# The last layer norm of a graph network: blocks of rows taken in turns of seven and shared between VectorE and ScalarE

**Profile.** One profiled execution on the slowest core, in us unless ns is written; L12 is line 12 of the kernel. 1 busy time (PEld: TensorE's weight loads), 2 busy tenths in 40 slices (PEclk: granted clock), 3 DMA queues, 4 the chain that ended last, 5 costly groups with the idle time before them and its releaser, 6 DMA issues. The chain is left out here.

```text
span 5886.7 us, 90032 instructions
## 1 busy us (share of the span) xinstructions
PE 4431.2 (75%) x15674; PEld 2855.0 (48%) x15674; DVE 4502.7 (76%) x10491; ACT 2474.0 (42%) x5619; POOL 4020.0 (68%) x3908
## 2 busy tenths in 40 slices
PE   9978788887778877289999979966666666666662
PEld 5555555555555554266666644434334343433341
DVE  7969999999999987778888879955555555555557
ACT  2233443433434333277777747732222222222223
POOL 0057777777777776488888835567777777777772
PEclk9988888888888888699999989977777777777776
DMA  7779999999999998077777723355555566555654
GB/s 243 234 233 318 317 317 315 320 307 311 314 309 318 315 328 273 0 237 238 238 234 237 237 77 102 97 153 166 165 163 165 165 166 165 164 165 163 165 165 140
DMA packets 616263, 1286.12 MB, mean 218 GB/s; under 512 B 97960, under 2 KB 199816, under 8 KB 615390
## 3 DMA queue, kind: packets, MB, share of 16 engines
q0 software_dynamic: 199136, 621.61, 35.8%
q1 hardware_dynamic: 345405, 541.38, 27.9%
q10 hardware_dynamic: 71170, 117.38, 6.6%
HBM read 989.96 MB, written 290.03 MB: 217 GB/s over the span
## 5 line engine op out<-in xcount | busy, mean ns | idle before, releaser
L1678 POOL DMA_INDIRECT t_rows<-xj_rows,other x1540 | 1471.5, 956 | 485.5 <-issue 456.9
L1793 PE MATMUL ps_xsum<-t_rows,t_att 128*128 x3328 | 1243.1, 528 | 698.3 <-DVE t_att L1746 698.2
L1793 PEld LDWEIGHTS ps_xsum<-t_rows,t_att 128*128 128x128 f32 x3328 | 754.5, 253 | 1187.9 <-issue 887.7
L1746 DVE SCALAR_TENSOR_TENSOR t_att<-iota,local,t_att 128x128 f32<-128x128 f32 x1664 | 578.9, 348 | 914.2 <-ACT t_att L1712 909.7
L1712 ACT ACTIVATE t_att<-t_att,t_rows 128x128 f32<-128x128 f32 x1664 | 531.2, 389 | 1398.3 <-SPq L1659 1385.9
L943 PE MATMUL ps_q<-node_tab,hot 128*128 x3328 | 1061.8, 474 | 1.1 <-DVE s_prod L914 0.6
L804 POOL DMA_INDIRECT s_rows<-kv_rows,other x782 | 744.9, 953 | 261.3 <-issue 225.3
L804 POOL DMA_INDIRECT s_rows<-vk_rows,other x782 | 743.7, 951 | 238.7 <-issue 238.7
L1295 PE MATMUL ps_sum<-a_terms,a_hot 128*128 x3328 | 830.7, 393 | 70.2 <-DVE node_tab L1273 44.5
L943 PEld LDWEIGHTS ps_q<-node_tab,hot 128*128 128x128 f32 x3328 | 735.6, 232 | 275.2 <-DVE s_prod L914 109.0
L1223 POOL TENSOR_TENSOR a_terms<-a_terms,score 128x1040 f32<-128x1040 f32 x391 | 748.6, 1929 | 141.0 <-DMA a_terms<-v_edges 127.8
(11 more groups left out here) (272 smaller groups left out, 4218.2 us busy)
## 6 DMA issues: line engine op xcount, KB each, us to landing
v_edges<-s_rows SPq DMA_DIRECT2D x782, 260.0 KB, 4.3
a_terms<-v_edges SPq DMA_DIRECT2D x391, 520.0 KB, 4.3
t_att<-a_rows ACTq DMA_DIRECT2D x416, 256.0 KB, 3.4
t_rows<-xj_rows SPq DMA_DIRECT2D x3072, 1.0 KB
kv_rows<-kv_out SPq DMA_DIRECT2D x97, 260.0 KB, 2.2
vk_rows<-kv_out SPq DMA_DIRECT2D x194, 130.0 KB, 2.2
t_rows<-xj_rows,other POOLq DMA_INDIRECT x1540
n_v<-kv_rows SPq DMA_DIRECT2D x97, 130.0 KB, 2.7
```

The source lines that it names most:

```text
L1678: pool.indirect_dma_start(out=rows[:, at:at + XW], out_offset=None, in_=t["xj_rows"], in_offset=bass.IndirectOffsetOnAxis(ap=t["other1"][: ...
L1746: dve.scalar_tensor_tensor(w, t["iota"][:, :], t["local1"][:, g * U + k:g * U + k + 1], w, ALU.is_equal, ALU.mult)\
L1793: nc.tensor.matmul(ps_sum[g % 4][:, k, :], att[g % ATT_RING][:, k, :], xj[k], start=True, stop=True)\
```

**Old kernel.**

- median of 3 runs: 5890.64 us (5889.65 to 5892.05)
- the profiled execution's own time: 5888.46 us
- its span in the trace: 5886.7 us
- busy over the span: VectorE, ScalarE: 4502.7 us (76%), 2474.0 us (42%)
- VectorE, from 5812 to 5882 us: busy 70.00 of 70.00 us, 364 instructions
- ScalarE, the same stretch: busy 26.48 us, 91 instructions
- DMA engines, the same stretch: share 0.49, 169 GB/s
- a store of `finish`, from issue to landing: 1.7 us (median)
- issue of one such store on SyncE: 0.333 us (median)

**Reference program.**

```python
def _layernorm(x, axis=-1, eps=1e-05):
    m = jnp.mean(x, axis=axis, keepdims=True)
    v = jnp.var(x, axis=axis, keepdims=True)
    return (x - m) / jnp.sqrt(v + eps)
...
def reference(x, src, dst, edge_type_64, ...):
    ...
    edge_index = jnp.stack([src, dst])
    x = _layernorm(x + _L0_gnn_ref(x, edge_index, edge_type_64, ...), axis=-1)
    x = _layernorm(x + _L1_gnn_ref(x, edge_index, ...), axis=-1)
    return x
```

**Patch.** Only `finish` is changed. The 98 blocks are taken in 14 turns of seven. Statistics, means and variances stay one instruction per block on VectorE, but are issued as seven statistics and then seven aggregations. Root and reciprocal are taken once a turn, on 128 x 7 numbers. A new VectorE instruction once a turn makes the shift, minus the mean times the reciprocal, for ScalarE, which normalises blocks 1, 3, 5 and 6 of a turn with `activation(Identity, scale, bias)`; VectorE normalises blocks 0, 2 and 4 as before. Normalisation of a turn is done a turn later than its statistics. SyncE issues all 98 stores, in the order of the blocks. The normalised rows have three buffers of seven blocks.

```diff
--- before.py
+++ after.py
@@ -1801,73 +1801,87 @@
             return ctx.enter_context(nc.semaphore(name))
 
         tab = t["node_tab"]
-        y = [ctx.enter_context(nc.sbuf_tensor(f"f_y{u}", [P, D], fp32)) for u in range(8)]
-        small = [ctx.enter_context(nc.sbuf_tensor(f"f_small{u}", [P, 16], fp32)) for u in range(8)]
+        W = 7
+        turns = NB // W
+        assert NB % W == 0
+        y = [ctx.enter_context(nc.sbuf_tensor(f"f_y{u}", [P, W, D], fp32)) for u in range(3)]
+        spreads = [ctx.enter_context(nc.sbuf_tensor(f"f_spreads{u}", [P, W, 6], fp32)) for u in range(2)]
+        moments = [ctx.enter_context(nc.sbuf_tensor(f"f_moments{u}", [P, W, 2], fp32)) for u in range(2)]
+        roots = [ctx.enter_context(nc.sbuf_tensor(f"f_roots{u}", [P, W], fp32)) for u in range(2)]
+        scales = [ctx.enter_context(nc.sbuf_tensor(f"f_scales{u}", [P, W], fp32)) for u in range(2)]
+        shifts = [ctx.enter_context(nc.sbuf_tensor(f"f_shifts{u}", [P, W], fp32)) for u in range(2)]
         eps, eps_set = ctx.enter_context(nc.sbuf_tensor("f_eps", [P, 1], fp32)), sem("f_eps_set")
-        stored = [sem(f"f_stored{u}") for u in range(8)]
-        spread, var_ready, std_ready, over_ready, normed = (sem(f"f_{n}") for n in ("spread", "var", "std", "over", "normed"))
+        stored = [sem(f"f_stored{u}") for u in range(3)]
+        spread, var_ready, std_ready, over_ready, shifted = (sem(f"f_{n}") for n in ("spread", "var", "std", "over", "shifted"))
+        normed_dve, normed_act = sem("f_normed_dve"), sem("f_normed_act")
+        by_dve, by_act = (0, 2, 4), (1, 3, 5, 6)
         block = ctx.enter_context(nc.Block())
-
-        def live(b):
-            return 0 <= b < NB
 
         @block.sync
         def _(sp):
-            for b in range(0, NB, 2):
-                sp.wait_ge(normed, b + 1)
-                r = rows_of(b)
-                sp.dma_start(t["out"][b * P:b * P + r, :], y[b % 8][0:r, :]).then_inc(stored[b % 8], 16)
-            for u in range(0, 8, 2):
-                sp.wait_ge(stored[u], 16 * len(range(u, NB, 8)))
+            for i in range(turns):
+                for w in range(W):
+                    if w in by_dve:
+                        sp.wait_ge(normed_dve, i * len(by_dve) + by_dve.index(w) + 1)
+                    else:
+                        sp.wait_ge(normed_act, i * len(by_act) + by_act.index(w) + 1)
+                    b = i * W + w
+                    r = rows_of(b)
+                    sp.dma_start(t["out"][b * P:b * P + r, :], y[i % 3][0:r, w, :]).then_inc(stored[i % 3], 16)
+            for u in range(3):
+                sp.wait_ge(stored[u], 16 * W * len(range(u, turns, 3)))
 
         @block.scalar
         def _(act):
             act.wait_ge(eps_set, 1)
-
-            def root(b):
-                act.wait_ge(var_ready, b + 1)
-                nc.scalar.activation(small[b % 8][:, 8:9], small[b % 8][:, 7:8], ACT.Sqrt, bias=eps[:, 0:1]).then_inc(std_ready, 1)
-
-            def store(b):
-                if b % 2:
-                    act.wait_ge(normed, b + 1)
-                    r = rows_of(b)
-                    act.dma_start(t["out"][b * P:b * P + r, :], y[b % 8][0:r, :]).then_inc(stored[b % 8], 16)
-
-            for i in range(NB + 3):
-                for lag, work in ((0, root), (3, store)):
-                    if live(i - lag):
-                        work(i - lag)
-            for u in range(1, 8, 2):
-                act.wait_ge(stored[u], 16 * len(range(u, NB, 8)))
+            for i in range(turns + 1):
+                if i < turns:
+                    act.wait_ge(var_ready, (i + 1) * W)
+                    nc.scalar.activation(roots[i % 2][:, :], moments[i % 2][:, :, 1], ACT.Sqrt, bias=eps[:, 0:1]).then_inc(std_ready, 1)
+                if i:
+                    p = i - 1
+                    act.wait_ge(shifted, i)
+                    if p >= 3:
+                        act.wait_ge(stored[p % 3], 16 * W * (p // 3))
+                    for w in by_act:
+                        b = p * W + w
+                        nc.scalar.activation(y[p % 3][:, w, :], tab[:, b * AW:b * AW + D], ACT.Identity,
+                                             scale=scales[p % 2][:, w:w + 1], bias=shifts[p % 2][:, w:w + 1]).then_inc(normed_act, 1)
 
         @block.vector
         def _(dve):
             dve.memset(eps[:, :], EPS).then_inc(eps_set, 1)
-
-            def measure(b):
-                dve.bn_stats(small[b % 8][:, 0:6], tab[:, b * AW:b * AW + D]).then_inc(spread, 1)
-
-            def invert(b):
-                dve.wait_ge(std_ready, b + 1)
-                dve.reciprocal(small[b % 8][:, 9:10], small[b % 8][:, 8:9]).then_inc(over_ready, 1)
-
-            def normalise(b):
-                dve.wait_ge(over_ready, b + 1)
-                if b >= 8:
-                    dve.wait_ge(stored[b % 8], 16 * (b // 8))
-                dve.tensor_scalar(y[b % 8][:, :], tab[:, b * AW:b * AW + D], small[b % 8][:, 6:7], small[b % 8][:, 9:10],
-                                  ALU.subtract, ALU.mult).then_inc(normed, 1)
-
-            def variance(b):
-                dve.wait_ge(spread, b + 1)
-                dve.bn_aggr(small[b % 8][:, 6:8], small[b % 8][:, 0:6]).then_inc(var_ready, 1)
-
-            for i in range(NB + 2):
-                for lag, work in ((2, invert), (0, measure), (2, normalise), (0, variance)):
-                    if live(i - lag):
-                        work(i - lag)
-            dve.wait_ge(normed, NB)
+            for i in range(turns + 1):
+                p = i - 1
+                if i:
+                    dve.wait_ge(std_ready, i)
+                    dve.reciprocal(scales[p % 2][:, :], roots[p % 2][:, :]).then_inc(over_ready, 1)
+                if i < turns:
+                    for w in range(W):
+                        b = i * W + w
+                        dve.bn_stats(spreads[i % 2][:, w, :], tab[:, b * AW:b * AW + D]).then_inc(spread, 1)
+                        if w == 0 and i:
+                            dve.wait_ge(over_ready, i)
+                            dve.scalar_tensor_tensor(shifts[p % 2][:, :], moments[p % 2][:, :, 0], -1.0, scales[p % 2][:, :],
+                                                     ALU.mult, ALU.mult).then_inc(shifted, 1)
+                elif i:
+                    dve.wait_ge(over_ready, i)
+                    dve.scalar_tensor_tensor(shifts[p % 2][:, :], moments[p % 2][:, :, 0], -1.0, scales[p % 2][:, :],
+                                             ALU.mult, ALU.mult).then_inc(shifted, 1)
+                if i < turns:
+                    if i >= 2:
+                        dve.wait_ge(normed_act, (i - 1) * len(by_act))
+                    for w in range(W):
+                        dve.wait_ge(spread, i * W + w + 1)
+                        dve.bn_aggr(moments[i % 2][:, w, :], spreads[i % 2][:, w, :]).then_inc(var_ready, 1)
+                if i:
+                    if p >= 3:
+                        dve.wait_ge(stored[p % 3], 16 * W * (p // 3))
+                    for w in by_dve:
+                        b = p * W + w
+                        dve.tensor_scalar(y[p % 3][:, w, :], tab[:, b * AW:b * AW + D], moments[p % 2][:, w, 0:1], scales[p % 2][:, w:w + 1],
+                                          ALU.subtract, ALU.mult).then_inc(normed_dve, 1)
+            dve.wait_ge(normed_dve, turns * len(by_dve))
 
 
 # ---- launch: one core; inputs and outputs as the reference has them ----
```

**Estimate beforehand.** VectorE, busy all through the last stage, was taken as the bound: 4.8 us start, 13 turns of 3.98 (51.7) and 4.9 us end make 61.4 us, 18.7 less than before, hence 5872 us, range 5867 to 5880.

**After the run.** Change in run time: -0.29%.

The changed kernel takes 5870.98 us (median of 8 runs, 5868.12 to 5878.19) against 5889.67 us for the kernel before in the same comparison (8 runs, 5882.24 to 5892.05). The ratio is 0.9971, with a 95% interval of 0.996 to 0.9982: between 11 and 24 us faster, 18.7 us by the medians, and inside the predicted range.

The account below looks back on a forecast made before the run.

Parts of the forecast that it names:

- priced by starts: VectorE in the last stage: seven blocks cost 3.98 us by distances between instruction starts, against 5.46 us before.
- the batching: VectorE, last stage: one reciprocal a turn at 0.05 us instead of seven, plus one new shift estimated at 0.1 us.
- The strongest way to no gain: VectorE, last stage: seven like instructions in a row don't overlap, making a turn 5.5 us and the time about 5893 us.
- the prediction's own ends: Last stage outside its 13 full turns: 4.8 us ahead of them and 4.9 us after them.
- The aggregations: VectorE, last stage: seven aggregations a turn, priced at 0.09 us each by starts.
- The start: Turn 0 of the last stage: 2.9 us plus 1.9 us, with first root and table load not hidden, 4.8 us.
- the end of the stage: After the last full turn: reciprocal and shift 0.4 us, four blocks on ScalarE 2.4, last store 2.1, together 4.9 us.
- ScalarE's four blocks: ScalarE after the last full turn: four normalisations at 0.60 us each with scale and bias, 2.4 us.
- one store: End of the last stage: the last store's issue and landing, 2.1 us.
- SyncE, at 0.33 us an issue: SyncE, last stage: seven store issues a turn take 2.3 us, so it should not set the pace.

**Why the prediction was right, and which term was off.**

**The main cause.** VectorE sets the pace of the last stage before and after, and the change took the starts of four normalisations in seven away from it. Seven blocks cost it 5.43 us before and 3.85 us after, and it is busy 48.00 of 48.00 us in the middle of the stage after the change. The prediction said this, priced by starts: 5.46 and 3.98 us. With the turns of seven kept and all seven normalisations put back on VectorE, the turn was 5.14 us and the time not told apart from the kernel before (ratio 0.9998, interval 0.9988 to 1.0007). The difference, 5.14 - 3.85 = 1.29 us, is four starts of 0.32 us. ScalarE takes the four in 2.06 us, with 1.59 us a turn left idle, so VectorE never waits for it in the full turns.

**What the batching does.** In the prediction's sum the batching stood as six reciprocals fewer in a turn (0.30 us) and one shift more (0.1 us), and it gave no price for moving the normalisations without it. The runs do; the table has the length of the last stage in one profiled execution of each kernel:

| last stage | block by block | in turns of seven |
|---|---|---|
| all normalisations on VectorE | 80.1 us | 78.2 us |
| four of seven on ScalarE | 71.2 us | 62.8 us |

Batching alone gains 1.9 us, moving alone 8.9 us, both 17.3 us: 6.5 us come only with both. The traces point to the shift that ScalarE needs. Seven blocks cost VectorE 5.43 us (neither), 5.14 (batching alone), 4.73 (moving alone) and 3.85 (both), so 5.14 + 4.73 - 5.43 - 3.85 = 0.59 us come only with both. Block by block the shift holds VectorE 0.12 us, four times in seven blocks, which is 0.48 of these 0.59; once a turn, on seven numbers a row, it stands between two statistics that are 0.36 us apart instead of 0.33. Over 14 turns 0.59 us would be 8.3; the start and end of the stage, longest with both (8.9 us beyond 14 turns, 4.1 before), take 1.8 of it back. That the shift is the reason is read from the starts; no run takes the shift alone away.

**Seven like instructions in a row.** The strongest way to no gain was that like instructions in a row would take their full durations, which would have made a turn 5.5 us. (With the prediction's own ends that is 81.2 us for the stage and about 5892 us in all, not the 5893 it gave.) They overlap as unlike ones do: seven statistics in 2.38 us, which is 0.33 apart where one lasts 0.40, seven aggregations in 0.55 us, 0.07 apart where one lasts 0.15. The aggregations were forecast at 0.09 apart; that is why the turn is 3.85 us and not the forecast 3.98, 1.6 us over 13 turns.

**The start**, from the first statistics to the first reciprocal, was forecast at 4.8 us and took 4.57.

**The step that failed: the end of the stage, forecast at 4.9 us, took 8.1.** The forecast had reciprocal and shift (0.4 us), ScalarE's four blocks (2.4) and one store (2.1) in a row, and said that SyncE, at 0.33 us an issue, would not set the pace. The larger miss is SyncE. With stores coming back to back it issues one every 0.50 us, so that seven take 3.5 of the 3.85 us of a turn: it keeps up in the middle, but at 5860.07 us, half a microsecond before the last reciprocal, the 14 stores of the last two turns lie ahead of it, and the last is issued at 5866.5, 2.5 us after the last normalisation ends. The forecast had nothing for this row. The smaller miss is ScalarE: when the last reciprocal came it was 0.6 us into the four blocks of the turn before, as its program has them behind the root of the last turn, and it ended at 5864.01, 3.4 us after the reciprocal instead of 2.8. The last store's issue and landing took 2.2. So the 3.2 us too little are 2.5 from SyncE, 0.6 from ScalarE and 0.1 from the store. With the four last stores of ScalarE's blocks issued by ScalarE the stage was 61.5 us, 1.3 shorter, in one execution. The rest of the 2.5 did not come back; in that run the DMA engines were at a share of 0.99 in four microseconds near the end, with 343 GB/s.

The 0.33 us came from stores that SyncE issued 1.55 us apart, one for every second block. They did not have to be that far apart: where the normalisations were moved block by block, SyncE issued all 98 stores alone, 0.68 us apart, and the median was still 0.333 us. First the stores of the kernel before, then those of that run:

```profile
L1819 SPq DMA_DIRECT2D out<-f_y x49: 332/333/390, 5809.8 to 5884.0; - x49
...
L1830 SPq DMA_DIRECT2D out<-f_y x98: 332/333/703, 5813.9 to 5879.6; - x98
```

The sum came as near as it did in part by luck, because the errors were of opposite sign: 0.2 and 1.6 us less, 3.2 us more than forecast, 62.8 us where 61.4 were expected. That the median of 5870.98 us is within 1 us of the forecast is luck too, as the runs lie 10 us apart. Even without the luck, 3.2 us more would have stayed inside the range: the mechanism that sets the 13 full turns was right. The clock of the matrix engine has no part in it; that engine does nothing in this stage.

**What to carry to other kernels.**

When one engine is busy all through a stage, price a change there by the distance between starts, not by durations, and check that the engine that takes the work over still has idle time in each turn. Work moved to another engine often needs a small preparation on the first one; its fixed cost can eat much of the gain when paid per block (here a moved block saved 0.18 us instead of 0.32) and almost none when paid once a batch. A cost of issuing that was read from well-spaced stores is a lower bound: look at it back to back, and count the backlog in the drain of the last batch, where nothing hides it.

**What was not expected of the hardware.**

A store of 128 KB (128 rows of 1 KB) was issued by SyncE in 0.333 us (median) when stores came 1.55 or 0.68 us apart. Over the changed kernel's 98 stores the median was 0.449 us, and back to back the starts were about 0.50 us apart. One issuing engine so fed the DMA engines 262 GB/s, at a share of 0.75, where two reached 343 GB/s at 0.99. The Trainium skill, "DMA: Bandwidth & Descriptors", section "Issuing engines are not separate DMA queues", says that issuing from several engines saves only the time that the sequencer takes to start a transfer, and calls that usually small beside the transfer. In this kernel, with stores of 128 KB, issuing from one engine was the limit, by the two rates above; whether through its sequencer or through the queue behind it, no run separates.

The first root's table load took 1.28 us, and the root itself started 1.30 us after the load did (5808.85 to 5810.15). The Trainium skill, "ScalarE: Activation LUTs", section "What ACT_TABLE_LOAD costs", counts a drain of about 1.38 us in addition to the load; in this row the root starts 0.02 us after the load ends.
